# A decoder layer on eight cores: the first sequence's dt projection directly behind silu, other TensorE steps behind it

**Trace summary.** How to read it: one execution, slowest core, us unless ns; L and a number is a source line. 1 busy time by engine, 2 the same in 40 slices (tenths; PEclk the granted TensorE clock), 3 DMA queues, 4 the chain that set the end, 5 groups by cost and what they waited for, 6 DMA issues and landing times.

```text
span 124.6 us, 3438 instructions; the slowest of 8 cores (123.9 to 124.6 us)
## 1 busy us (share of the span) xinstructions
PE 115.5 (93%) x839; PEld 94.0 (75%) x839; DVE 109.4 (88%) x718; ACT 104.7 (84%) x362; POOL 91.1 (73%) x197
## 2 busy tenths in 40 slices
PE   6989799997999999999999999999999999999980
PEld 4677377794688777798788878877697988988670
DVE  5356769879999999999999999999999999999472
ACT  4357978999999999999988899699889899899631
POOL 5663865879799999998979998659888988751000
PEclk9999999999999999999999999999999999999999
DMA  3898000000000000000000000000000000010001
GB/s 73 139 277 274 2 8 5 0 0 0 0 5 3 0 0 0 3 0 8 0 0 3 0 8 0 3 0 5 3 0 0 0 0 8 3 42 0 0 5 42
DMA packets 2573, 2.86 MB, mean 23 GB/s; under 512 B 245, under 2 KB 2170, under 8 KB 2554
## 3 DMA queue, kind: packets, MB, share of 16 engines
q1 hardware_dynamic: 2410, 2.57, 7.9%
q10 hardware_dynamic: 144, 0.07, 0.2%
HBM read 2.38 MB, written 0.26 MB: 21 GB/s over the span
## 4 chain that ended last, share of the span: by engine, by line
PE 51%; DVE 19%; POOL 11%; ACT 7%; issue 7%; DMA 2%; POOLq 0%; ACTq 0%; DVEq 0%
PE ps_probsT L1702 11%; PE ps_ctx L1702 9%; PE ps_scores L1702 8%; PE ps_rank L1702 7%; DVE top L989 6%; PE ps_rank L1982 6%; DVE split L1005 5%; PE ps_b L1702 3%; PE ps_d L1702 3%; DMA vec<-in_early 2%; POOL gap L887 2%; POOL fall L897 2%; PE ps_e L1702 2%; PE ps_c L1702 1%; DVE rest L1005 1%
## 5 line engine op out<-in xcount | busy, mean ns | idle before, releaser
L989 DVE MAX8 top<-split 128x8 f32<-128x128 f32 (+1 forms) x180 | 37.3, 257 | 0.4 <-DVE split L1005 0.3
L1005 DVE MATCH_REPLACE8 split<-top,split 128x64 f32<-128x64 f32 (+1 forms) x120 | 28.2, 242 | 0.0
L887 POOL TENSOR_TENSOR gap<-sc_sb,top 128x256 f32<-128x256 f32 x31 | 19.0, 615 | 3.8 <-DVE top L989 3.4
L1702 PE MATMUL ps_scores<-kmaskT,qT 128*128 128x256 f32 x62 | 19.5, 396 | 0.7 <-ACT sc_sb L1225 0.3
L1702 PE MATMUL ps_probsT<-ident_sb,fall 128*128 128x128 f32 x124 | 19.8, 282 | 0.0
L897 POOL TENSOR_TENSOR fall<-sc_sb,top 128x256 f32<-128x256 f32 x31 | 18.9, 615 | 1.2 <-PE ps_probsT L1702 1.1
L1702 PEld LDWEIGHTS ps_probsT<-ident_sb,fall 128*128 128x128 f32 x124 | 16.8, 191 | 1.5 <-issue 0.7
L1702 PEld LDWEIGHTS ps_ctx<-vaug,prT 128*128 128x128 f32 x120 | 16.1, 191 | 0.7 <-ACT prT L1540 0.2
L1702 PE MATMUL ps_ctx<-vaug,prT 128*128 128x9 f32 x120 | 15.5, 239 | 0.0
L1982 PE MATMUL ps_rank<-ident_sb,gap 128*128 128x128 f32 x62 | 12.6, 285 | 1.1 <-ACT barredT L1523 0.2
L1518 ACT ACTIVATE nonzeroT<-signT 128x256 bf16<-128x256 bf16 x31 | 12.9, 416 | 0.8
(11 more groups left out here) (391 smaller groups left out, 297.9 us busy)
## 6 DMA issues: line engine op xcount, KB each, us to landing
w_sb<-in_w SPq DMA_DIRECT2D x2, 256.0 KB
wts<-in_weights SPq DMA_DIRECT2D x2, 192.0 KB, 5.3
tok<-in_by_token SPq DMA_DIRECT2D x1, 384.0 KB
win_sb<-in_in_proj_w SPq DMA_DIRECT2D x1, 256.0 KB, 5.0
cst<-in_late SPq DMA_DIRECT2D x1, 204.0 KB, 5.3
x_sb<-in_x SPq DMA_DIRECT2D x1, 192.0 KB, 5.7
ctx_sb<-in_ctx SPq DMA_DIRECT2D x1, 192.0 KB, 6.1
out<-out_sb SPq DMA_DIRECT2D x1, 128.0 KB, 1.8
```

Of the source, the lines that this page charges most:

```text
L887: g_.tensor_tensor(gap[:, u % MARKS, :, :], sc_sb[:, s, :, :], top[:, s, :, TOPK - 1:TOPK].broadcast_to([P, HG, S]), ALU.subtract)\
L989: ins = v.max(top[:, s, j, 8 * r:8 * r + 8], left(j))
L1005: ins = v.match_replace(after(j), top[:, s, j, 8 * r:8 * r + 8], left(j), TAKEN)
L1702: return t.matmul(out_, lhsT, rhs, start=start, stop=stop)
```

**Starting point.**

| | before |
|---|---|
| time, median of 3 runs | 126.58 us (126.51 to 126.66) |
| the profiled execution | 126.52 us, span of its slowest core 124.6 us |
| spans of the 8 cores | 123.9 to 124.6 us |
| busy share of the span | PE 93%, DVE 88%, ACT 84%, POOL 73% |
| granted TensorE clock, mean of a core | 0.993 to 1.000 |
| chain that ended last, shares | PE 51%, DVE 19%, POOL 11%, ACT 7% |

**Reference program.**

```python
xn = _rmsnorm(x, norm_scale)
xc = causal depthwise conv of xn + conv_b           # 4 taps
xc = xc * sigmoid(xc)                               # silu
dt_raw, v, gate_raw = split(xc @ in_proj_w, 3)
dt = clip(softplus(dt_raw + dt_bias), 0.001, 2.0)
v_in = rope(v) * dt                                 # 32-token chunks, cumulative sums of -dt
...                                                 # chunk scans, carries, head_mix
out = x + (final * sigmoid(gate_raw)) @ out_proj_w
x = layernorm(x + out)
scores = (x @ Wq + bq) @ (ctx @ Wk + bk).T / sqrt(8)   # per head
top 32 of 128 scores kept, softmax, times values, @ Wo
x = layernorm(x + attention); x = layernorm(x + ffn(x))
```

**Change tried.** Eleven steps near the start of the list stand in another order; no step is added or removed and no function changes. On TensorE, the dt projection goes ahead of the turn of x and of the score weights, the score weights go behind the value projection, and the four constant matmuls of `warm.3` go up to `warm.2`. On ScalarE, the copy of the score weights (`wqc_copy`) goes from ahead of `dt_exp` to behind it. VectorE and GpSimd keep their orders.

```diff
-    warm.2 setup_idents.0 conv_exp.0 conv_cap.0 x_turn.0 conv_sigmoid.0 wqc.0 warm.3 k_copy_low.0 silu.0 project_dt.0
-    wqc_copy.0 project_values.0 dt_exp.0 kw.0 xT_copy.0 dt_cap.0 bias.0 softplus.0 rope.0 squares.1 cum.0 bias_copy.0
-    mixer_residual.0 rope_sum.0 kw_copy.0 project_gate.0 vin.0 cap_cum.0 mk.0 gate_exp.0 warm.4 gate_cap.0 decay.0
-    setup_mix.0 chunk_cum.0 decays.0 chunk_decay.0 state.0 chunk_exps.0 mk_copy.0 rms.1 raw_start.0 seed.0
+    warm.2 warm.3 setup_idents.0 conv_exp.0 conv_cap.0 conv_sigmoid.0 k_copy_low.0 silu.0 project_dt.0 x_turn.0
+    project_values.0 wqc.0 dt_exp.0 wqc_copy.0 kw.0 xT_copy.0 dt_cap.0 bias.0 softplus.0 rope.0 squares.1 cum.0
+    bias_copy.0 mixer_residual.0 rope_sum.0 kw_copy.0 project_gate.0 vin.0 cap_cum.0 mk.0 gate_exp.0 warm.4 gate_cap.0
+    decay.0 setup_mix.0 chunk_cum.0 decays.0 chunk_decay.0 state.0 chunk_exps.0 mk_copy.0 rms.1 raw_start.0 seed.0
```

**Forecast.** No engine was taken as full: the first sequence's mixer is a chain of short hand-overs, ahead of VectorE's top-k. The late key product's delay gave 126.58 + 0.35 = 126.93 us, range 126.6 to 127.2.

**Effect.** Run time stayed within half a per cent, up by 0.28%.

| | before | after |
|---|---|---|
| time, median of 10 runs each | 126.51 us | 126.88 us |
| ratio, 95% interval | | 1.0028 (1.0019 to 1.0038) |
| the profiled execution, span of its slowest core | 124.6 us | 124.5 us |
| spans of the 8 cores | 123.9 to 124.6 us | 124.0 to 124.5 us |

A forecast was written before the change was run, and what follows sets the result against it.

The forecast's parts named there:

- The early dt: TensorE: dt projection starts at about 9.06 instead of 9.69, 0.63 us sooner; lost at ScalarE's softplus, about 10.9.
- The key product: TensorE: needs the score weights' copy, which ends at 10.80, so starts at 10.85 instead of 10.46.
- From the bias to shrink: ScalarE's in-order queue: the 0.94 us from 11.62 to 12.56 stay, so shrink starts near 12.95.
- From the scan to the end: Scan starts 0.33 to 0.39 us behind its 12.97; later steps follow, most of it at the end: 0.35 us.
- The strongest way to the other side: ScalarE not held by bias and key copies, or TensorE catches up: about 126.1 us; faster by over 0.2%: chance 0.15.
- an oversized term: The delay carried from the scan to the kernel's end, forecast as 0.35 us added to 126.58.

The follow-up runs named there:

- the first four experiments: Changed kernel with score weights ahead of values (0.9992), softplus ahead of copies (1.0021), or gate exponential behind decays (1.0032); kernel before with only score weights late (1.0029).

**Why the prediction was right, and where its steps were off.**

**The main cause.** The changed kernel took 126.88 us against 126.51, ratio 1.0028 (1.0019 to 1.0038), because TensorE makes the score weights behind the value projection. Their copy on ScalarE is then late, and the key product, which needs it, starts 2.10 us behind the start of silu's product instead of 1.76. With the score weights put back ahead of the values, and all else of the change kept, the ratio to before was 0.9992 (0.9981 to 1.0002). With the score weights moved behind the values alone, the dt projection behind the turn of x as before, it was 1.0029 (1.0020 to 1.0037).

**The early dt.** The prediction put the dt projection at 9.06 us in place of 9.69 and said that the gain is lost at softplus, because ScalarE stands at the copies of the score weights and of x first. Both held: counted from the start of silu's product, the dt projection went from 0.99 to 0.35 us, and softplus from 2.08 to 2.10. It hadn't said that an early softplus would be worthless anyway. With softplus put ahead of the copies, it started at 1.53 us, shrink stayed at 4.07 and the ratio at 1.0021 (1.0010 to 1.0031); the scan only waited longer for shrink.

**The key product.** Forecast 0.39 us later, measured 0.34. Four pairs of 128-column float32 matmuls from the dt projection on were taken at 0.26 us each, 1.03 us in all; on seven of the eight cores they took 0.99 to 1.00, the first 0.32 to 0.33 and each of the others 0.22 to 0.23.

**From the bias to shrink.** This is the step that was mis-sized. The prediction let the 0.94 us from bias copy to shrink stay. It became 0.82 (11.66 to 12.48), so shrink came 0.21 us later and not 0.39. In the kernel before, on its slowest core, shrink at 12.56 stood behind two things that ended almost together:

```profile
11.91 0.56 DVE L622 TENSOR_TENSOR step_sum<-cc 128x124 f32<-128x124 f32 x1
...
12.26 0.28 ACT L1330 ACTIVATE ge<-ps_probsT 128x128 f32<-128x128 f32 x1
```

The gate exponential (`ge`) ended at 12.54, and VectorE's `step_sum`, the operand of shrink, at 12.47. ScalarE's queue went back by 0.34 us with the key product, `step_sum` didn't (it started 3.21 us behind silu's product before, 3.23 after). It was done at 11.92; only the queue was left, and shrink started 0.18 us behind the start of the gate exponential instead of 0.30. So 0.12 us that shrink waited for `step_sum` before were absorbed. In all four variants that keep this order on ScalarE, `step_sum` is done earlier against the gate exponential than in the kernel before, and in all four it is 0.81 to 0.82 us from bias copy to shrink; no run moved `step_sum` alone. That `step_sum` took 0.29 us after and 0.56 before (further below) matters for the kernel before only: with 0.56 us it would have been done at 12.19 in the changed kernel, still ahead of shrink. ScalarE taking its instructions in order is what the delay rests on: with the gate exponential moved behind the decays, shrink started at 3.80 us instead of 4.07. The Trainium skill, page "PSUM — Partial Sum Buffer", section "Engine vs sequencer instructions", calls the queues of ScalarE, VectorE and GpSimd strictly first in, first out. The trace agrees: in the changed kernel ScalarE idles 0.56 us up to 11.66 for the bias, though the key product, whose copy stands next in its queue, had ended at 11.19 (10.50 + 0.69).

**From the scan to the end.** The prediction took the delay at the scan, 0.33 to 0.39 us, through mix, output projection and norm to the first scores, and most of it to the end. At the scan 0.20 us were measured, at the first scores 0.23, and at the last VectorE instruction 0.23 (113.51 to 113.74, counted as above). From the second sequence's convolution to the last VectorE instruction it is 105.53 us in both kernels, and 105.54 to 105.60 in the six variants that were run: what is lost ahead of that convolution is neither won back nor made worse behind it.

**What the reasoning missed.** It took the first scores for the gate to the rest. With the scan freed (the gate exponential behind the two decay exponentials on ScalarE) the first scores started 0.51 us sooner than in the changed kernel, and the time stayed at 1.0032 (1.0022 to 1.0042) of before. A second chain leads from the key product over `mk` (made of it and the output projection), ScalarE's queue and GpSimd's marks to the convolution of the second sequence on TensorE, and was within 0.04 us of the first (8.21 against 8.25 us when it alone was late). With that chain freed alone (the second sequence's rms factor behind its squares on ScalarE, the head mixing matrix ahead of the gate cap on GpSimd) the ratio was 1.0022 (1.0009 to 1.0035), with both freed 0.9984 (0.9975 to 0.9994). The forecast survived because the late key product shifted both chains alike.

**The strongest way to the other side** was that ScalarE would not be held by the bias, with the early dt coming through at about 126.1 us. ScalarE idled 0.56 us at the bias copy, against 0.24 before, so that didn't happen.

**The size.** 126.93 us was forecast and 126.88 measured, 0.35 us over before. The eight cores' timelines account for 0.23 us on the median core; the interval of the measurement, 0.24 to 0.48 us, begins there. The rest is shown only in part. It isn't a matter of the slowest core alone: over all fast executions on record the mean span of a core rose by 0.37 us (124.14 before, 31 executions of the session of the first four experiments; 124.51 after, nine executions; two sessions, in which the medians of the kernel before differ by 0.03), and the span of the slowest core by 0.38 (124.52 to 124.90). The profiled execution of the changed kernel, with a mean of 124.31, was a favourable one. A small part of that shows in the traces: on core 1 the dt projection, standing behind the five empty matmuls, started 0.57 us behind silu's product instead of 0.35, and its last VectorE instruction came at 113.89, 0.15 us behind the median. In the five profiles with the changed order of TensorE (the changed kernel and the four variants that alter the other engines only), the key product was late by 0.04 to 0.46 us on 8 of 40 cores, 0.04 us on the mean of all; in the profile of the changed kernel it was late on one core, 0.02 us on the mean. Over the mean of the cores instead of their median, the last VectorE instruction moved by 0.27 us. What makes up the other 0.1 us or so stays open. So part of the closeness of the forecast is that an oversized term (0.35 against 0.23) met a remainder of the same sign.

**What to carry to other kernels.**

When a step moves, look for the first wait behind its consumer on every engine that takes its work in order: here a product that enters the first scores only 5.7 us later held a scan, since its copy stood ahead of the scan's operand in ScalarE's queue. Compare two traces from a common event on the same core, not from the start of the span: the data arrived up to 1 us apart, four times the effect. And before calling one chain the limit, free it alone: if the next wait takes over at once, a second chain of the same length was beside it, and only freeing both pays.

**What the runs showed of the hardware.**

**A VectorE and a GpSimd instruction beside each other.** VectorE's `step_sum`, a subtraction with two operands in SBUF, took 0.56 us in the kernel before and 0.29 us after, the same instruction on the same shape. What differs is GpSimd's `vin` product beside it. The two in the kernel before, on core 0:

```profile
11.51 0.46 POOL L602 TENSOR_TENSOR vin<-vrot,dt_ 128x128 f32<-128x128 f32 x1
...
11.55 0.56 DVE L622 TENSOR_TENSOR step_sum<-cc 128x124 f32<-128x124 f32 x1
```

and in the changed kernel, on core 0:

```profile
10.83 0.46 POOL L602 TENSOR_TENSOR vin<-vrot,dt_ 128x128 f32<-128x128 f32 x1
...
11.41 0.29 DVE L622 TENSOR_TENSOR step_sum<-cc 128x124 f32<-128x124 f32 x1
```

Started 0.04 us behind `vin`, `step_sum` ends 0.14 us behind its end (12.11 against 11.97); started behind it, it takes 0.29. All eight cores of each kernel show the same durations, and so do six variants: 0.55 to 0.56 us in the two where `vin` starts 0.04 us ahead of it, 0.29 in the two where `vin` is over. In the last two another GpSimd product, `mixkron`, runs into it, and it takes 0.39 and again ends 0.14 us behind GpSimd's end (11.90 against 11.76):

```profile
11.36 0.40 POOL L751 TENSOR_TENSOR mixkron<-cst 128x128 f32<-128x128 f32 x1
...
11.51 0.39 DVE L622 TENSOR_TENSOR step_sum<-cc 128x124 f32<-128x124 f32 x1
```

The Trainium skill, page "SBUF — State Buffer", section "Who interferes with whom", says that a VectorE instruction with two SBUF inputs contends with a GpSimd instruction that reads SBUF, and that what contends is a shared port pair with an exclusive lock. This trace agrees in that `step_sum` ends only behind GpSimd's product, with 0.27 us lost; but it ends 0.14 us behind it and not the 0.29 that it takes alone, so half of its time runs beside the other.

VectorE's three carry steps are a weaker case. With the gate exponential behind the decays they took 0.61 us, with GpSimd's `xs` starting beside the third of them; with the second sequence's chain freed as well, `xs` starts ahead of the first and runs into them, and they took 0.80. The first rows are of the former, the others of the latter:

```profile
13.64 0.61 DVE L1074 SCALAR_TENSOR_TENSOR fin<-ecar,carr,fin 128x32 f32<-128x32 f32 x3
...
14.06 0.45 POOL L540 TENSOR_TENSOR xs<-x_sb,rms 128x128 f32<-128x128 f32 x1 [0.18 <-ACT rms L1258]
```

```profile
13.80 0.80 DVE L1074 SCALAR_TENSOR_TENSOR fin<-ecar,carr,fin 128x32 f32<-128x32 f32 x3
...
13.64 0.40 POOL L540 TENSOR_TENSOR xs<-x_sb,rms 128x128 f32<-128x128 f32 x1
```

But in the first of these runs GpSimd's `mixkron` (13.47 to 13.88) ran beside the first carry step without making it longer (0.24 us), and with the second sequence's chain freed alone the three took 0.77 us though `xs` was over and only the mark instructions ran beside them. So an early GpSimd step can have a price where it meets a VectorE step of the chain; which instructions pay it isn't shown for the carry steps, as it is read from the overlap only, and no run moved `xs` alone.
